# A vision block with a mixture-of-experts MLP: single-pass row, logit and mean products, three blocks copied out of PSUM, a split store

### Which function is being tuned?

```python
h = tokens(x)                    # 16x16 patches @ W_lin.T + b_lin, class token, positions; cls_tok in front
h = h + attention(layernorm(h))  # focused linear attention, 16 heads; 3-tap convolution; w_proj, b_proj
xf = layernorm(h)                # 38 tokens an image, D = 256
logits = xf @ gate_w.T + gate_b                                # 8 experts
logits = logits * rsqrt(mean(logits * logits) + eps) * rms_w
g = max(softmax(logits / 0.5))                                 # of each token
norm_g = g / (g + 1e-6)
hid = gelu(einsum('nd,edh->neh', xf, w1) + b1)                 # 8 experts x 512
y = einsum('neh,ehd->ned', hid, w2) + b2
h = h + (y * norm_g[:, None, None]).sum(axis=1)                # all experts are summed
```

### What does the change do?

The values that feed the row broadcasts (`r2`, `gate_n`), the token means and the gate's weights are split in a high and a low float32r part, on GpSimd, or for the means on ScalarE and VectorE. TensorE takes each product as float32r matmuls that add in PSUM. The logits use the parts `x_hi` and `x_lo` that the MLP has anyway, with 16 columns (weights high and low) for `x_hi` and 8 for `x_lo`. The token means' product moves from ahead of block 4 to behind block 9. VectorE copies blocks 0 to 2 out of their banks before the row is there, and multiplies them from SBUF by the row in PSUM; ScalarE's copy of the row moves to its block 2. The logits are taken out of PSUM in two operations a tile. The second half of the output is stored as two transfers of 64 partitions, from SyncE and ScalarE. The weight load that waits for the key-value products is the one of index 6 and waits for two of them, where it was index 5 and one. The residual additions sit one block later.

The declarations of the semaphores are left out:

```diff
...
 
 LOADS = [1] * MT
 IN_FLIGHT = 3
-PAUSE_AT = 5
+PAUSE_AT = 6
 ROWS_AFTER = 1
 ALL_ROWS = 4 * 16
 LAG = 5
...
 POOL_LO = 12
 POOL_FIRST = 6
 LO_LATE = 4
-RESIDUAL_AT = (8, 10)
+RESIDUAL_AT = (9, 11)
 FIRST_HIDDEN = 4
+MEAN_AT = 9
 GATE_AT = MT - 4
 GROUPS = 4
 GATE_STEPS = 14
...
         lin_sum = sb("lin_sum", [128, PKT])
         proj_sum = sb("proj_sum", [128, KT])
         proj_neg = sb("proj_neg", [128, KT])
-        mean_sb = sb("mean_sb", [128, TOK])
+        mean_hl = sb("mean_hl", [128, 2, TOK], F32R)
+        ident_r = sb("ident_r", [TT, TT], F32R)
+        gate_hl = sb("gate_hl", [128, KT, 2 * EXPERTS], F32R)
+        r2_hl = sb("r2_hl", [TT, 2, NT], F32R)
+        n_hl = sb("n_hl", [TT, 2, NT], F32R)
         group_w = sb("group_w", [128, 128])
+        group_r = sb("group_r", [128, 128], F32R)
         fixed_mean = sb("fixed_mean", [128, SEQ + 1])
         w_mid = sb("w_mid", [128, KT])
         b2_sum = sb("b2_sum", [128, KT])
...
         ps_y = ps[:, 4:6, 0:TOK]
         ps_var2 = ps[0:TT, 1, 0:NT]
         ps_r = ps[:, 1, 0:TOK]
-        ps_logit = ps[0:TT, 4, 0:NT * EXPERTS].rearrange("p (t n) -> p t n", t=NT)
+        ps_logit = ps[0:TT, 4, 0:NT * 2 * EXPERTS].rearrange("p (t n) -> p t n", t=NT)
         ps_n = ps[:, 1, 0:TOK]
         by_image = lambda ap: ap.rearrange("p (i s) -> p i s", i=IMG)
 
...
                 if i >= IN_FLIGHT:
                     sp.wait_ge(ld_w[i - IN_FLIGHT], 16)
                 if i == PAUSE_AT:
-                    sp.wait_ge(kvp_ps, 1)
+                    sp.wait_ge(kvp_ps, 2)
                 sp.dma_start(w_raw[:, first:first + n, :], w_pieces[:, first:first + n, :]).then_inc(ld_w[i], 16)
                 first += n
                 if i == ROWS_AFTER:
...
                     sp.dma_start(row_sb[:, :], rows).then_inc(ld_rows, 16)
                     sp.dma_start(head_rows[:, :], head_of).then_inc(ld_rows, 16)
                     sp.dma_start(b1_sb[:, :], b1).then_inc(ld_rows, 16)
-            for k in range(KT):
-                sp.wait_ge(out_ok, k + 1)
-                sp.dma_start(out[:, k, :], out_sb[:, k, :]).then_inc(stored, 16)
-            sp.wait_ge(stored, 16 * KT)
+            sp.wait_ge(out_ok, 1)
+            sp.dma_start(out[:, 0, :], out_sb[:, 0, :]).then_inc(stored, 16)
+            sp.wait_ge(out_ok, KT)
+            sp.dma_start(out[0:64, 1, :], out_sb[0:64, 1, :]).then_inc(stored, 16)
+            sp.wait_ge(stored, 16 * (KT + 1))
 
 
         @block.tensor
...
             def broadcast(dst, value, done):
 
                 for t in range(NT):
-                    mm = pe.matmul(dst[:, toks[t]], value[:, t:t + 1].to_broadcast([TT, 128]), ident[0:TT, 0:TT],
-                                   start=True, stop=True)
+                    for part in range(2):
+                        mm = pe.matmul(dst[:, toks[t]], value[:, part, t:t + 1].to_broadcast([TT, 128]),
+                                       ident_r[:, :], start=(part == 0), stop=(part == 1))
                 mm.then_inc(done, 1)
 
             def variance(dst, done):
...
 
             def mean_of_tokens():
 
-                pe.wait_ge(mean_ok, 1)
-                pe.matmul(ps_m, group_w[:, :], mean_sb[:, :], start=True, stop=True).then_inc(m_ps, 1)
+                pe.wait_ge(group_ok, 1)
+                pe.wait_ge(mean_lo_ok, 1)
+                for part in range(2):
+                    mm = pe.matmul(ps_m, group_r[:, :], mean_hl[:, part, :], start=(part == 0), stop=(part == 1))
+                mm.then_inc(m_ps, 1)
 
             def key_half(t, k):
 
...
             def hidden(m):
                 weights_ready(m)
                 if m >= HBUF:
-                    pe.wait_ge(u_ok, m - HBUF + 1)
+                    before = m - HBUF
+                    pe.wait_ge(*((hid_out, before + 1) if before < UBUF else (u_ok, before + 1)))
                 hidden_part(m, 0, range(3), start=True)
                 hidden_part(m, 1, range(3), stop=True).then_inc(hid_ps, 1)
 
...
             variance(ps_var2, var2_ps)
             hidden(2)
             hidden(3)
-            pe.wait_ge(r2_ok, 1)
-            broadcast(ps_r, r2, r_ps)
-
-            pe.wait_ge(ld_rows, ALL_ROWS)
+            pe.wait_ge(ident_ok, 1)
+            pe.wait_ge(r2_hl_ok, 2)
+            broadcast(ps_r, r2_hl, r_ps)
+
+            pe.wait_ge(gate_hl_ok, 2)
             for t in range(NT):
                 for k in range(KT):
-                    mm = pe.matmul(ps_logit[:, t, :], hc2[:, k, toks[t]], gate_sb[:, k, :],
-                                   start=(k == 0), stop=(k == KT - 1))
+                    pe.matmul(ps_logit[:, t, :], x_hi[:, k, toks[t]], gate_hl[:, k, :],
+                              start=(k == 0), stop=False, skip_group_check=True)
+                    mm = pe.matmul(ps_logit[:, t, 0:EXPERTS], x_lo[:, k, toks[t]], gate_hl[:, k, 0:EXPERTS],
+                                   start=False, stop=(k == KT - 1), skip_group_check=True)
             mm.then_inc(logit_ps, 1)
-            mean_of_tokens()
             for m in range(FIRST_HIDDEN, MT):
                 hidden(m)
+                if m == MEAN_AT:
+                    mean_of_tokens()
                 if m == GATE_AT:
-                    pe.wait_ge(gate_v, NT + GATE_STEPS)
-                    broadcast(ps_n, gate_n, n_ps)
+                    pe.wait_ge(n_hl_ok, 2)
+                    broadcast(ps_n, n_hl, n_ps)
                 if m >= LAG:
                     pe.wait_ge(g_lo_ok, m - LAG + 1)
                     back(m - LAG, 0)
...
             split_next(HI_AFTER["squares"])
             act.activation(scratch[:, :], blank[:, 0:1], ACT.Gelu)
             split_next(HI_AFTER["norm"])
-            act.wait_ge(r_ps, 1)
-            act.activation(r_bc[:, :], ps_r, ACT.Copy).then_inc(r_ok, 1)
             act.wait_ge(mean_ps, 1)
-            act.activation(mean_sb[:, :], ps_m, ACT.Copy).then_inc(mean_ok, 1)
+            act.activation(mean_hl[:, 0, :], ps_m, ACT.Copy).then_inc(mean_ok, 1)
             act.wait_ge(ld_rows, ALL_ROWS)
             for m in range(MT):
                 act.wait_ge(u_ok, m + 1)
+                if m == UBUF - 1:
+                    act.activation(r_bc[:, :], ps_r, ACT.Copy).then_inc(r_ok, 1)
                 if m >= GBUF:
                     act.wait_ge(g_lo_ok, m - GBUF + 1)
                 act.activation(gel[:, m % GBUF, :], u[:, m % UBUF, :], ACT.Gelu,
...
                 if m == MT - 2:
                     act.wait_ge(n_ps, 1)
                     act.activation(row_bc[:, :], ps_n, ACT.Copy).then_inc(n_ok, 1)
+            act.wait_ge(out_ok, KT)
+            act.dma_start(out[64:128, 1, :], out_sb[64:128, 1, :]).then_inc(stored, 16)
 
 
         @block.vector
...
                 dve.tensor_tensor(x_lo[:, k, :], hc2[:, k, :], f32(x_hi[:, k, :]), ALU.subtract).then_inc(x2_lo, 1)
             dve.wait_ge(sq2_ok, KT)
             dve.tensor_tensor(sq_both[:, :], sq[:, 0, :], sq[:, 1, :], ALU.add).then_inc(sq2_sum, 1)
+
+            def take_out(m):
+
+                dve.wait_ge(hid_ps, m + 1)
+                dve.tensor_copy(u[:, m, :], ps[:, HID_BANKS[m], 0:TOK]).then_inc(hid_out, 1)
+
+            take_out(0)
             dve.wait_ge(var2_ps, 1)
             dve.tensor_scalar(var_e[:, :], ps_var2, LN_EPS, None, ALU.add).then_inc(var2_ok, 1)
+            for m in range(1, UBUF):
+                take_out(m)
 
             def scale(m):
 
+                if m < UBUF:
+                    dve.wait_ge(hid_out, m + 1)
+                    dve.tensor_tensor(u[:, m, :], u[:, m, :], ps_r, ALU.mult).then_inc(u_ok, 1)
+                    return
                 dve.wait_ge(hid_ps, m + 1)
-                if m >= UBUF:
-                    dve.wait_ge(g_hi_ok, m - UBUF + 1)
+                dve.wait_ge(g_hi_ok, m - UBUF + 1)
+                if m == UBUF:
+                    dve.wait_ge(r_ok, 1)
                 dve.tensor_tensor(u[:, m % UBUF, :], ps[:, HID_BANKS[m % HBUF], 0:TOK], r_bc[:, :],
                                   ALU.mult).then_inc(u_ok, 1)
 
...
                 dve.wait_ge(r2_ok, 1)
                 dve.wait_ge(ld_rows, ALL_ROWS)
                 for t in range(NT):
-                    dve.scalar_tensor_tensor(out=lg[:, 0, t, :], in0=ps_logit[:, t, :], scalar=r2[:, t:t + 1],
-                                             in1=gate_b, op0=ALU.mult, op1=ALU.add).then_inc(gate_v, 1)
+                    dve.scalar_tensor_tensor(out=lg[:, 1, t, :], in0=ps_logit[:, t, 0:EXPERTS], scalar=r2[:, t:t + 1],
+                                             in1=gate_b, op0=ALU.mult, op1=ALU.add).then_inc(logit_sum, 1)
+                for t in range(NT):
+                    dve.wait_ge(logit_sum, t + 1)
+                    dve.scalar_tensor_tensor(out=lg[:, 0, t, :], in0=ps_logit[:, t, EXPERTS:2 * EXPERTS],
+                                             scalar=r2[:, t:t + 1], in1=lg[:, 1, t, :],
+                                             op0=ALU.mult, op1=ALU.add).then_inc(gate_v, 1)
 
```

(29 more changed lines are left out.)

### Where does the old version spend its time?

How to read it: one execution, slowest core, us unless ns; L and a number is a source line. 1 busy time by engine, 2 the same in 40 slices (tenths; PEclk the granted TensorE clock), 3 DMA queues, 4 the chain that set the end, 5 groups by cost and what they waited for, 6 DMA issues and landing times.

```text
span 93.6 us, 2145 instructions; the slowest of 8 cores (92.7 to 93.7 us)
## 1 busy us (share of the span) xinstructions
PE 87.4 (93%) x774; PEld 77.6 (83%) x774; DVE 66.0 (70%) x184; ACT 64.2 (69%) x140; POOL 23.5 (25%) x29
## 2 busy tenths in 40 slices
PE   6997999999998899999999999999999999999950
PEld 2164558775878699999999999999999999999940
DVE  1326952899869540687999999999999973364270
ACT  5400025878997999899989898999766866448000
POOL 1200001027796909999800050000000000000000
PEclk9999999999999999999999999999999999999999
DMA  1969999742988768786977840000000000000011
GB/s 21 187 154 292 229 290 357 188 129 28 285 211 236 214 175 219 214 208 178 275 240 219 216 145 0 0 7 0 4 0 0 0 0 0 7 0 0 0 67 67
DMA packets 8257, 11.83 MB, mean 126 GB/s; under 512 B 1384, under 2 KB 3896, under 8 KB 8248
## 3 DMA queue, kind: packets, MB, share of 16 engines
q1 hardware_dynamic: 8104, 11.65, 45.8%
q10 hardware_dynamic: 144, 0.05, 0.2%
HBM read 11.39 MB, written 0.31 MB: 125 GB/s over the span
## 4 chain that ended last, share of the span: by engine, by line
PE 76%; DVE 8%; DMA 6%; ACT 4%; SPq 2%; issue 1%
PE ps L657 29%; PE ps L429 29%; DMA xl_raw<-xl 6%; PE ps L492 3%; PE ps L463 3%; ACT w_hi L727 3%; PE ps L530 2%; PE ps L435 1%; PE ps L585 1%; PE ps L698 1%; PE ps L603 1%; PE ps L442 1%; PE ps L556 1%; PE ps L502 1%; DVE xl_raw L875 1%
## 5 line engine op out<-in xcount | busy, mean ns | idle before, releaser
L840 ACT ACTIVATE gel<-u,b_sb 128x304 f32<-128x304 f32 x32 | 17.4, 544 | 8.5 <-DVE u L1058 8.5
L1058 DVE TENSOR_TENSOR u<-ps,r_bc 128x304 f32<-128x304 f32 x32 | 14.7, 462 | 8.0 <-PE ps L657 5.3
L657 PE MATMUL ps<-x_hi,w_hi 128*128 128x304 f32 x64 | 19.7, 309 | 0.3 <-ACT x_hi L825 0.3
L429 PE MATMUL ps<-g_hi,w_hi 128*128 128x304 f32 x64 | 19.4, 304 | 0.0
L429 PE MATMUL ps<-g_lo,w_hi 128*128 128x304 f32 x64 | 19.4, 303 | 0.0
L429 PE MATMUL ps<-g_hi,w_lo 128*128 128x304 f32 x64 | 19.3, 302 | 0.0
L657 PE MATMUL ps<-x_hi,w_lo 128*128 128x304 f32 x64 | 19.3, 302 | 0.0
L657 PE MATMUL ps<-x_lo,w_hi 128*128 128x304 f32 x64 | 18.9, 303 | 0.0
L727 ACT ACTIVATE w_hi<-w_raw 128x512 fp32r<-128x512 f32 x32 | 18.9, 618 | 0.0
L1139 DVE TENSOR_TENSOR g_lo<-gel,g_hi 128x304 fp32r<-128x304 f32 x32 | 16.0, 500 | 2.1 <-ACT g_hi L844 2.0
L844 ACT ACTIVATE g_hi<-u,b_sb 128x304 fp32r<-128x304 f32 x32 | 17.1, 535 | 0.0
(11 more groups left out here) (123 smaller groups left out, 106.9 us busy)
## 6 DMA issues: line engine op xcount, KB each, us to landing
w_raw<-w_pieces SPq DMA_DIRECT2D x36, 256.0 KB, 3.9
xl_raw<-xl SPq DMA_DIRECT2D x6, 144.0 KB, 5.3
xl_raw<-xl SPq DMA_DIRECT2D x6, 128.0 KB, 5.1
out<-out_sb SPq DMA_DIRECT2D x2, 152.0 KB, 1.8
con_sb<-consts SPq DMA_DIRECT2D x1, 115.0 KB, 7.2
head_rows<-head_of SPq DMA_DIRECT2D x1, 80.0 KB
vec_sb<-vecs ACTq DMA_DIRECT2D x1, 53.0 KB, 3.2
gate_sb<-gate_w SPq DMA_DIRECT2D x1, 8.0 KB
```

What stands on the lines that cost most here:

```text
L429: mm = pe.matmul(dst, a, b, start=(first and n == 0), stop=(last and n == 2))
L657: mm = pe.matmul(ps[:, HID_BANKS[m % HBUF], 0:TOK], w, x[:, k, :], start=(start and n == parts[0]), stop=(stop and n == parts[-1]))
L840: act.activation(gel[:, m % GBUF, :], u[:, m % UBUF, :], ACT.Gelu, bias=b1_sb[:, m:m + 1]).then_inc(gelu_ok, 1)
L1058: dve.tensor_tensor(u[:, m % UBUF, :], ps[:, HID_BANKS[m % HBUF], 0:TOK], r_bc[:, :], ALU.mult).then_inc(u_ok, 1)
```

### What were the times without the change?

| | before |
|---|---|
| median of 2 runs | 100.09 us (99.72 to 100.47) |
| profiled execution: time, span of its slowest core | 95.66 us, 93.7 us |
| span of the cores | 92.7 to 93.7 us |
| PE busy | 87.4 us (93%), 774 instructions |
| DVE, ACT, POOL busy | 66.0, 64.2, 23.5 us |
| chain that ended last | PE 76%, DVE 8%, DMA 6%, ACT 4% |
| PE clock granted | full in all but the last slices |
| output store | 2 transfers of 152 KB, 1.8 us to landing |

### Faster or slower?

The kernel now needs 1.4% more time.

The change made the kernel slower by 1.35%: the ratio to the kernel before is 1.0135 (95% interval 1.0081 to 1.0189). The medians of all runs are 97.70 us (11 runs) after and 96.03 us (10 runs) before. The two runs of the kernel before known at the time of the prediction had been 99.7 and 100.5; later ones lay mostly between 95.3 and 96.4.

A forecast was written before the change was run, and what follows sets the result against it. The prediction took TensorE to bound the kernel where the change acts; 0.3 + 0.4 + 0.2 - 0.25 + 0.1, about 0.75 us saved, gave 99.4 us, between 98.3 and 100.6 in 8 cases of 10.

The forecast's parts named there:

- The store: At the kernel's end: the split store moves the same bytes and was given 0.1 us of saving.
- Rows and logits on TensorE: Between blocks 3 and 4, and gate's rows: rows 0.45 for 0.66 us, twice, 0.4 saved; logits 0.9 for 1.13, 0.2 saved.
- The wait for the row: Before the norm's rows: two more dependent GpSimd operations, 0.3 to 0.4 us each, end about 37.0, past 36.75: 0.25 lost.
- The means: Between blocks 3 and 4: 0.60 us becomes two 304-column instructions of 0.14, so 0.28: 0.3 saved.
- The first back product: Way to the first Gelu: direct PSUM row read removes a copy, but TensorE did not wait for that chain; no size.
- The way to slower that was named: From 41 to 46 us: busy VectorE frees four banks late, with the row's wait costing over a microsecond: 100.7 us.

### Why was the prediction wrong?

**What was forecast.** 99.4 us against 100.09, faster by 0.7%, with a range of 98.3 to 100.6. (Its own terms, 0.75 us in all, give 99.3.) Measured was a ratio of 1.0135, slower by 1.35%. The absolute 97.7 us lies below the range, as runs of the kernel before in that comparison had a median of 96.03; by the ratio the change ended about 2% away on the slow side of the forecast.

**The main cause.** The split store, and the row and logit products in two parts, made the path longer: the forecast had both as savings, and it put no price on a wait at the first back product. With only the store put back to one transfer, the changed kernel's steps from the first hidden matmul (the MLP's first) to the end fell from 61.89 to 61.36 us. With only the rows and logits put back to plain float32 it was 61.41. With both it was 60.86, where the kernel before had 60.97, and the ratio fell from 1.0135 to 1.0031 (0.9995 to 1.0068).

**The store.** The second half of the output was stored as two transfers instead of one. The forecast gave this 0.1 us of saving, since it moves the same bytes. It cost 0.53 us, the largest term. From VectorE's last end to the end of the span it was 2.76 us with two transfers of 76 KB from SyncE and ScalarE, and 2.23 us with one of 152 KB. Each issue took 0.54 or 0.55 us instead of 0.34, and the transfers landed 2.1 and 2.3 us after the issue's start instead of 1.8. The bytes were not the price. Counted from VectorE's end, the first packet started 0.34 us later, ScalarE's packets only another 0.31 to 0.38 us behind SyncE's, and the last one ended 0.53 us later. This step failed in its sign. The Trainium skill's page "DMA: Bandwidth & Descriptors" says in "Issuing engines are not separate DMA queues" that transfers started by several engines interleave on the same 16 DMA engines and that only issue time is saved. The trace agrees that no bandwidth was won. Of issue time there was none to save here: one issue of 0.34 us became two of 0.54 and 0.55 side by side, and no run issues both halves from one engine.

**Rows and logits on TensorE.** The rows and logits went from plain float32 products to two float32r parts. The forecast had a row product with half the passes (at 304 columns a plain float32 instruction takes 0.30 us, a float32r one 0.14) take 0.45 us instead of 0.66, the gate's rows the same, and the logits 0.9 instead of 1.13, together 0.6 us. None came. Rows and logits took 1.86 us where they took 1.79. The stretch up to block 4 was 0.08 shorter once plain float32 was put back. The gate's rows took 0.61 us (79.50 to 80.11 on core 0) where they had taken 0.58 (78.97 to 79.55). Twelve logit matmuls start about 0.10 us apart, whether they have 16 or 8 columns; six float32r matmuls of 114 columns take 0.68 us together, about as long as the six instructions of the plain form. The failed step is the belief that passes set the rows' price, and that the logits, for which the forecast itself named the weight loads as the pace, would still get shorter. At these sizes the number of instructions, each with its weight load, went with the time, and splitting a float32 product into two float32r ones leaves six instructions of six, and twelve of twelve.

**The wait for the row.** The row of the layer norm is now split on GpSimd before TensorE can use it. The forecast took 0.25 us for two more GpSimd operations between the power and the first row matmul. The delay was 0.20 us in the median core, so the step was right in size, but partly by luck. The two operations took 0.18 and 0.19 us, not 0.3 to 0.4 each, and the low part was ready at 37.49, about 0.05 us after TensorE could have gone on. The other 0.15 us passed between the low part's end and the first row matmul, a term that the forecast did not have.

**The means.** The token means' product was split too and moved into the loop. The forecast was 0.3 us saved, two instructions of 0.14 for 0.60. Ahead of block 4 the stretch lost 0.43 us although rows and logits grew by 0.08, so 0.51 went; in the loop, where the two matmuls now stand, 0.21 us came. The difference, 0.30, is the forecast's. In the loop the two matmuls took the 0.28 us that were forecast for them; the other 0.07 is a step between matmuls that is shorter by under 1 ns throughout the loop, and is not explained. But most of this saving turned into a wait, and that is the next point.

**The first back product.** The first matmul of the MLP's second layer needs VectorE's subtraction behind the first Gelu. The forecast said that TensorE did not wait for the chain from the row to the first Gelu, and gave a loss there no price. The step to that product grew from 1.67 to 2.13 us, so 0.46 us of stall. Two things ate the slack. TensorE reached the product sooner with the means gone; and VectorE's subtraction ended later, 3.91 us from the first row matmul, not 3.62. With rows and logits in their old form it was back at 3.61, and 0.23 us of stall remained. So half of the stall is the means' saving, handed back, as far as the steps' lengths show it; no run put the means back alone. In the kernel before, the changed one and the one with rows and logits put back, on all eight cores, the subtraction ended 0.37 to 0.39 us after GpSimd went from one weight subtraction to the next, however early it had begun, and ran up to 1.10 us for work that takes 0.47 when GpSimd is idle. That change of operation came 3.54 us after the first row matmul, not 3.24, because GpSimd made the row's two parts first, and by these rows this is the other half of the stall. The row that ScalarE no longer copies first helped VectorE to start sooner (2.52 us after the first row matmul, not 2.97 to 3.10, where the logits are in their old form) and did not make it end sooner. The Trainium skill's page "GPSIMD Engine Reference", section "Specifications", has GpSimd's SBUF interfaces shared with VectorE, with contention for VectorE instructions with two SBUF inputs. This subtraction has two, and the rows agree: it took 0.47 us alone and 1.06 to 1.10 beside GpSimd in the changed kernel and the one with rows and logits put back.

**The sum.** 0.20 for the row, 0.43 less up to block 4, 0.46 of stall, 0.21 for the means in the loop, 0.05 less up to VectorE's end and 0.53 for the store give 0.92 us, as the traces have it (60.97 to 61.89). 1.35% of 95.6 us is 1.3 us. In the runs kept the mean span of all cores grew by 1.07 us (93.26 in 12 runs of a later comparison, 94.33 in 7), 0.15 more than these steps, and the slowest core's distance from that mean grew from 0.36 to 0.70 us. That 0.15 and the last 0.34 us are not explained. The distance stayed at 0.66 us with store, rows and logits put back (0.71 with the store alone, 0.56 with the rows and logits alone). It arises ahead of the first hidden matmul, as from there on the cores agree to 0.05 us. The weight loads' later pause had no effect on the step from the first key matmul to the first hidden one (19.02 us with the pause put back, 19.04 without). In the profiled executions the cores were apart already when that first key matmul started (12.7 to 13.7 us before, 13.0 to 14.4 after), and the pause changes nothing before 18 us.

**The way to slower that was named.** It was VectorE giving the four banks back too late for an earlier TensorE. TensorE's waits show none for a bank at the hidden products; VectorE did become the one waited for, but through the subtraction ahead of the first back product, at 0.46 us and not over a microsecond.

### What carries over to other kernels?

For matmuls of few columns count instructions, not passes: splitting a plain float32 product into float32r parts paid here only where the columns are many (304 columns: 0.60 us down to 0.28; 114 and fewer: nothing), and the splitting puts small operations on another engine in front, which also delay that engine's next work. When a saving brings an engine sooner to its next wait, price that wait from the last operation of its chain, and look at what else runs beside that operation. The last store is better left in one transfer here: the tail grew by 0.53 us when it was split over two issuing engines.

### What did the runs show of the hardware that was not expected?

- Two stores issued at the same moment from SyncE and ScalarE took 0.54 and 0.55 us each to issue, one alone 0.34, and landed 0.3 and 0.5 us later than the one transfer of twice the size. The second one's packets began 0.31 to 0.38 us behind the first one's. The Trainium skill's "DMA: Bandwidth & Descriptors" puts a fixed part of about 2.0 us on a transfer in "Anatomy of one DMA — SWDGE (gpsimd) path", a path other than the one used here; the store here shows 1.8 to 2.3 us with no gain from half the bytes.
- A VectorE subtraction of 304 columns with both inputs in SBUF took 0.45 to 0.50 us with GpSimd idle. Where GpSimd began its next weight subtraction meanwhile, it took 0.52 to 1.18 us, and in all 72 such cases of three traces it ended 0.37 to 0.39 us after that change.
- float32r matmuls of 8 and 16 columns start 0.10 us apart, of 114 columns 0.11, of 304 columns 0.14, each with a weight load of its own. The two instructions of a plain float32 matmul take 0.09 us each at 8 columns, 0.11 at 114 and 0.30 at 304.
